# Swin blocks of a four-stage image kernel: pairs of 8x8 areas become quads, and POOL takes the subtraction of the maxima

## The chip, the cores and the metric

The kernel runs on one core of one Trainium2 chip. The metric is the device time in microseconds (us) of one execution. The engines are named as in the profile: PE is TensorE's matmul, PEld its weight load, DVE is VectorE, ACT is ScalarE, POOL is GpSimd, and SP is the queue that issues the DMAs.

## The reference, cut to what matters

Four layers follow each other on an input of 8 x 64 x 64 x 64 (images, channels, rows, columns). Layers 0 and 1 are attentions over all 4096 pixels, layer 3 is an adaptive blur; the change touches none of them. Layer 2 is what changes: a LayerNorm over the channels and two Swin blocks, the second with the image rolled by 4.

```python
def _block(x, H, W, shift, mask, ...):
    h = layernorm(x, n1g, n1b).reshape(B, H, W, Cc)
    if shift > 0: h = jnp.roll(h, (-shift, -shift), (1, 2))
    xw = ...                      # areas of 8x8 pixels, N = 64 tokens each
    q, k, v = ...                 # xw @ qw + qb, 8 heads of 8 channels
    attn = jnp.einsum('bhnd,bhmd->bhnm', q, k) + bias[None]   # + mask if shifted
    attn = jax.nn.softmax(attn, axis=-1)
    o = jnp.einsum('bhnm,bhmd->bhnd', attn, v) ...
    x = shortcut + (o @ pw + pb)
    h2 = layernorm(x, n2g, n2b)
    return x + (gelu(h2 @ f1w + f1b) @ f2w + f2b)
t = layernorm(t, pe_g, pe_b)
for i, shift in enumerate((0, 4)): t = _block(...)
```

## The kernel before

The program runs two attention stages, then `_swin` twice (plain, then shifted), then the blur. `_swin` is what the change rewrites. In the profiled execution the plain block runs from about 3700 us to 4920 us of the span, and the shifted one from about 4934 us to 6080 us.

Each image (NI = 8) is worked in four chunks (NC = 4), 32 chunks for each block. A chunk is 8 rows of the upper half of the image on partitions 0 to 63 and 8 rows of the lower half on partitions 64 to 127, 512 pixels each: eight pairs of 8x8 areas. Three stages overlap, written out by hand into one order for each engine:

- A (of the next chunk): the norms, then the matmuls for queries and keys (`L1309`) and for values (`L1318`). The plain block has two norms here (LA = 2), the shifted block one. A norm is a chain over the engines: mean (PE, `L1217`), subtract (DVE `centre`), square (ACT `squares`), sums of squares (PE, `L1223`), variance (ACT), power -1/2 (POOL `power`, `L1000`), spread over the partitions (PE, `L1234`), multiply (DVE `normal`), scale and bias (ACT `scaled`).
- B (of this chunk), for each pair: POOL multiplies the keys by a mask of the heads (`kb`, `L1012`), PE makes the scores (`L1251`), DVE adds the bias (`L1126`), takes the maxima (`L1130`) and adds their negatives (`L1134`), ACT takes the exponentials (`L1052`), PE transposes (`L1260`), ACT copies them out (`L1059`), PE multiplies by the values (`L1276`), and DVE divides by the sums (`outputs`, every second pair).
- C (of the chunk before): transpose and projection, residual, second norm, first layer of the MLP (`L1358`), Gelu (`L1080`, after a load of ACT's table) and, at the start of the next iteration (F), the second layer (`L1365`).

Every engine runs its own list in order and waits on semaphores. PE's list, with one pair a step, is the visit of C and A, `scores` of the next pair, `transposes` of this pair, `products` of the last pair. The scores of one pair are two matmuls, one for each half of the partitions: 64 rows of the array by 64 columns, 512 moving columns in fp32. Their keys tile holds all eight heads side by side, each masked to its 8 channels. The score tile `s_ps` has two banks, one for each of two pairs in flight, and so have `pt_ps`, `s1`, `s2` and `p`.

The main part is a hardware loop over the images (`Fori`), four chunks in each turn; waits inside it compare with values held in registers. The first and last iterations are written out.

## Time and profile before

| what | value |
|---|---|
| median of 3 runs (lowest, highest) | 6515.67 us (6513.88, 6518.07) |
| the profiled execution's own time | 6491.53 us |
| its span | 6489.7 us |
| mean granted TensorE clock | 0.963 of full speed |
| PE busy | 5961.9 us, 92% |
| DVE busy | 4737.1 us, 73% |
| ACT busy | 3996.4 us, 62% |
| POOL busy | 2413.5 us, 37% |
| stretch 4050 to 4350 us (plain Swin): PE, DVE, ACT, POOL busy | 282.09, 223.70, 144.62, 113.82 us of 300, granted clock 0.99 |
| stretch 5250 to 5550 us (shifted Swin): the same | 274.23, 224.72, 143.62, 101.61 us of 300, granted clock 0.98 |

PE has the largest share everywhere, above 91% in both Swin blocks. Matmuls are pipelined, so that a record overlaps its neighbour; what a group of matmuls costs PE is the distance from its start to the start of the next group, and that is how the rows below are read. Where PE sits idle, the row says in brackets for how long and for whom.

### The profile page before, as it was taken

How to read it: one execution, taken by the hardware profiler on the slowest of the kernel's cores; microseconds unless marked ns; L12 is line 12 of the kernel's file. 1: busy time of each engine (PE TensorE's matmuls, PEld its weight loads, DVE VectorE, ACT ScalarE, POOL GpSimd, SP SyncE). 2: the span in 40 equal slices, each digit the busy share in tenths (PEclk: the TensorE clock that was granted, in tenths of full speed). 3: DMA queues.
4: the chain of work that ended last, by engine and by line, in shares of the span. 5: the costliest groups of instructions: out<-in, count | busy, mean ns of one | idle time of the engine just before them, and what ended most of it. 6: DMA issues, size and time to landing. Idle time of an engine off the chain costs nothing. (4 is left out here: it accounts for less than half of the span.)

```text
span 6489.7 us, 111795 instructions
## 1 busy us (share of the span) xinstructions
PE 5961.9 (92%) x40608; PEld 2413.4 (37%) x40608; DVE 4737.1 (73%) x7803; ACT 3996.4 (62%) x4861; POOL 2413.5 (37%) x2260
## 2 busy tenths in 40 slices
PE   7999999999999789999999799999997999999576
PEld 2222222222222222222222255555553545555355
DVE  6666666666666379999999677777775777777577
ACT  4777777777777557777777544544443444444465
POOL 2566665666656511112211133333342333333100
PEclk9999999999999989999999899999998999999787
DMA  1010110101100121111110000000001111110233
GB/s 38 16 25 15 32 25 14 27 13 32 25 7 17 24 46 36 36 36 36 30 31 19 19 13 15 16 16 15 18 11 25 17 18 16 16 18 15 70 105 101
DMA packets 214466, 179.54 MB, mean 28 GB/s; under 512 B 175712, under 2 KB 178528, under 8 KB 204704
## 3 DMA queue, kind: packets, MB, share of 16 engines
q1 hardware_dynamic: 213920, 172.23, 11.7%
q8 instruction: 347, 5.69, 0.4%
q14 instruction: 199, 1.63, 0.1%
HBM read 112.78 MB, written 47.71 MB: 25 GB/s over the span
## 5 line engine op out<-in xcount | busy, mean ns | idle before, releaser
L214 POOL TENSOR_TENSOR a_sum_p<-a_sum_p,a_p 128x512 f32<-128x512 f32 x960 | 1231.7, 1283 | 732.7 <-ACT a_p L265 730.7
L265 ACT ACTIVATE a_p<-a_s_ps 128x1024 f32<-128x1024 f32 x1024 | 1042.2, 1018 | 435.1 <-PE a_s_ps L460 429.6
L714 DVE TENSOR_SCALAR_CACHE_REDUCE a_p<-a_s_ps 128x1024 f32<-128x1024 f32 x1024 | 1212.7, 1222 | 68.0 <-PE a_s_ps L778 38.4
L680 ACT ACTIVATE a_p<-a_p,a_nrow 128x4096 f32<-128x4096 f32 x256 | 949.7, 3710 | 411.6 <-DVE a_nrow L717 411.6
L473 PE MATMUL a_acc<-a_p,a_vt 128*64 128x512 f32 x4096 | 1104.2, 617 | 0.6 <-ACT a_accs L251 0.6
L790 PE MATMUL a_acc<-a_p,a_vs 128*64 128x512 f32 x4096 | 999.0, 609 | 1.1 <-ACT a_res L687 1.1
L345 DVE TENSOR_SCALAR_CACHE_REDUCE a_srow<-a_s_ps 128x1024 f32<-128x1024 f32 x512 | 626.3, 1223 | 345.8 <-PE a_s_ps L448 345.0
L1052 ACT ACTIVATE w_p<-w_s 128x512 f32<-128x512 f32 x512 | 322.4, 630 | 870.1 <-DVE w_s L1134 868.5
L355 DVE TENSOR_REDUCE a_mparts<-a_s_ps 128x1 f32<-128x1024 f32 x512 | 626.1, 1223 | 239.0 <-PE a_s_ps L448 239.0
L1012 POOL TENSOR_TENSOR w_kb<-w_k,w_hmask 128x512 f32<-128x512 f32 x512 | 565.2, 1120 | 479.7 <-PE w_s_ps L1251 319.6
L1000 POOL TENSOR_TENSOR w_rstd<-w_var,w_minus_half 128x8 f32<-128x8 f32 x160 | 261.4, 1634 | 1070.9 <-ACT w_var L1033 1070.9
L448 PE MATMUL a_s_ps<-a_ks,a_qs 96*128 96x512 f16 x2048 | 627.1, 388 | 17.7 <-DMA a_ks<-a_hb 12.9
L460 PE MATMUL a_s_ps<-a_qs,a_ks 97*128 97x512 f16 x2048 | 620.7, 385 | 2.6 <-DMA a_qs<-a_mrow 2.1
L273 ACT ACTIVATE a_srow<-a_srow,a_zb 128x1024 f32<-128x1024 f32 x512 | 583.4, 1140 | 13.7 <-DVE a_zb L353 13.7
L1251 PE MATMUL w_s_ps<-w_kb,w_q 64*64 64x512 f32 x2048 | 577.6, 630 | 0.0
L642 POOL TENSOR_TENSOR a_rz<-a_z,a_minus_one 128x1 f32<-128x1 f32 x256 | 140.5, 549 | 1124.8 <-ACT a_p L680 1124.8
L1134 DVE TENSOR_TENSOR w_s<-w_s,w_nmx 128x512 f32<-128x512 f32 x512 | 399.4, 780 | 27.7
L1126 DVE TENSOR_TENSOR w_s<-w_s_ps,w_bias 128x512 f32<-128x512 f32 x512 | 352.4, 688 | 90.3 <-PE w_s_ps L1251 81.1
L460 PEld LDWEIGHTS a_s_ps<-a_qs,a_ks 97*128 97x128 f16 x2048 | 119.0, 98 | 791.9 <-issue 698.5
L778 PE MATMUL a_s_ps<-a_qs,a_ks 32*128 32x512 f16 x2048 | 372.2, 389 | 43.4 <-DMA a_ks<-a_packed 21.2
L790 PEld LDWEIGHTS a_acc<-a_p,a_vs 128*64 128x64 f32 x4096 | 251.1, 137 | 416.2 <-issue 414.0
L473 PEld LDWEIGHTS a_acc<-a_p,a_vt 128*64 128x64 f32 x4096 | 202.6, 134 | 435.8 <-issue 423.0
(169 smaller groups left out, 7559.0 us busy)
## 6 DMA issues: line engine op xcount, KB each, us to landing
bl_s<-bl_drow SPq DMA_DIRECT2D x8, 2048.0 KB, 7.3
a_xa<-x SPq DMA_DIRECT2D x8, 1024.0 KB, 7.3
a_xr<-x SPq DMA_DIRECT2D x16, 512.0 KB, 6.8
a_rden<-a_rrow SPq DMA_DIRECT2D x64, 128.0 KB, 2.9
after_attention<-a_res SPq DMA_DIRECT2D x64, 128.0 KB, 2.4
a_xa<-after_attention SPq DMA_DIRECT2D x8, 1024.0 KB, 7.5
a_xr<-after_attention SPq DMA_DIRECT2D x16, 512.0 KB, 8.5
a_qs<-a_packed SPq DMA_DIRECT2D x32, 256.0 KB, 4.6
```

Of the source, the lines that this page charges most:

```text
L214: e.tensor_tensor(sum_p[:, y], sum_p[:, y], p[:, kt % NP, CH:UQ], ALU.add).then_inc(addp_done, 1)
L265: e.activation(p[:, kt % NP], s_ps[:, slot_b(kt)].rearrange("p a n -> p (a n)"), ACT.Exp).then_inc(exp_done, 1)
L273: e.activation(row, row, ACT.Exp, bias=zb[:, g % 2, t:t + 1], accum_out=zp[:, g % 2, t, c:c + 1])\
L345: e.tensor_scalar(srow[:, (g * ZT + t) % 2, c], piece, 1.0, None, ALU.mult, ALU.max, accum_out=mparts[:, y, t, c:c + 1]).then_inc(max_done, 1)
L355: e.reduce_max(mparts[:, y, t, c:c + 1], piece, AXX).then_inc(max_done, 1)
L448: ins = e.matmul(s_ps[:, slot_a(a), j], qs[0:96, y, q:q + 128], ks[0:96, y, k:k + CH], start=True, stop=True)
L460: ins = e.matmul(s_ps[:, slot_b(kt), j], ks[:, y, kt * 128:kt * 128 + 128], qs[:, y, q + j * CH:q + j * CH + CH], start=True, stop=True)
L473: ins = e.matmul(acc[64 * j:64 * j + 64, :], vt[:, y, kt], p[:, kt % NP, j * CH:j * CH + CH], start=kt == 0, stop=kt == KT - 1)
L680: e.activation(p[:, s], p[:, s], ACT.Exp, bias=nrow[:, s:s + 1], accum_out=z[:, s:s + 1]).then_inc(exp_done, 1)
L714: e.tensor_scalar(p[:, s, c * PW:c * PW + PW], s_ps[:, c % 2].rearrange("p a n -> p (a n)"), 1.0, None, ALU.mult, ALU.max, accum_out=nm[:, ...
L790: ins = e.matmul(acc[64 * h:64 * h + 64, b], vs[:, s], p[:, s, n * CH:n * CH + CH], start=kt == 0, stop=kt == KT - 1)
L1251: ins = e.matmul(s_ps[r, i % 2], q[r, b, i % NW], kb[r, i % 4].rearrange("p h m -> p (h m)"), start=True, stop=True)
```

## The change

`_swin` is written anew around quads. A quad is two neighbouring pairs, four areas, and a chunk has four of them (NQ = 4), so an iteration has four steps in place of eight.

- Scores. The head mask `hmask4` covers four heads: channels are split into two groups of 32 rows (`hg`), and each matmul takes 32 rows of the array, 64 columns, and 256 moving columns (four heads of 64 keys). Eight such matmuls for a quad, where there were four of 64 rows and 512 moving columns for the same two pairs. The masked keys of a quad are 512 elements a partition in one instruction, where there were two of 512.
- Softmax. The bias add and the maxima are one instruction of 1024 elements for a quad on DVE; the negated maxima are added by POOL (`subtract`) in place, between DVE and ACT; the exponential and the copy of the transposes are one instruction of 1024 elements on ACT. `s_ps` and `pt_ps` now have one buffer of two banks: the next quad's scores wait for this quad's bias add.
- Order. The visits of the stages A and C are placed anew in four steps. The Gelu is the last thing of a chunk's iteration on ACT, behind the exponentials of the next quad; the second layer is in the first step of the next iteration, behind that quad's scores and the products.
- Loops. All iterations are written out; there is no `Fori` and no wait on a register in `_swin`.

The core of the diff:

```diff
-        kb = sb("kb", [128, 4, NH, WT])
-        s1 = sb("s1", [128, 2, NH, WT])
-        s2 = sb("s2", [128, 2, NH, WT])
+        kb = sb("kb", [128, 2, 2, 4, WT])
+        p = sb("p", [128, 2, 2 * CH])
...
+            def keys(n):
+                m = n // NQ
+                if n % NQ == 0:
+                    e.wait_ge(qk_done, m * 2 + 1)
+                if n >= 2:
+                    e.wait_ge(s_done, n - 1)
+                w0 = n % NQ * 2
+                e.tensor_tensor(kb[:, n % 2], k[:, m % 2, w0:w0 + 2].unsqueeze(2).broadcast_to([128, 2, 4, WT]),
+                                hmask4[:].unsqueeze(1).unsqueeze(3).broadcast_to([128, 2, 4, WT]), ALU.mult)\
+                    .then_inc(kb_done, 1)
+
+            def subtract(n):
+                e.wait_ge(soft_done, n * 2 + 2)
+                e.tensor_tensor(p[:, n % 2].rearrange("p (h m) -> p h m", m=WT), p[:, n % 2].rearrange("p (h m) -> p h m", m=WT),
+                                nmx[:, n % 2].unsqueeze(2).broadcast_to([128, 16, WT]), ALU.add).then_inc(less_done, 1)
+
+            for it, u, a, c, f in steps():
+                n = it * NQ + u
+                if u == 2 and c is not None:
+                    power(1, c)
+                if quad(n + 2):
+                    keys(n + 2)
+                if u == 0 and a is not None and LA == 2:
+                    power(0, a * LA)
+                if quad(n + 1):
+                    subtract(n + 1)
+                if u == 1 and a is not None:
+                    power(0, a * LA + LA - 1)
...
+            def exponentials(n):
+                e.wait_ge(less_done, n + 1)
+                e.activation(p[:, n % 2], p[:, n % 2], ACT.Exp).then_inc(e_done, 1)
...
+                if quad(n):
+                    transposed(n)
...
+                if quad(n + 1):
+                    exponentials(n + 1)
+                if u == 3 and has_c:
+                    gelu(c)
...
+            def scores(n):
+                m = n // NQ
+                e.wait_ge(kb_done, n + 1)
+                if n:
+                    e.wait_ge(soft_done, (n - 1) * 2 + 1)
...
+                for r in range(2):
+                    for h in range(2):
+                        for hg in range(2):
+                            rows = slice(64 * h + 32 * hg, 64 * h + 32 * hg + 32)
+                            ins = e.matmul(s_ps[64 * h:64 * h + 64, hg, r * 256:r * 256 + 256], q[rows, m % 2, n % NQ * 2 + r],
+                                           kb[rows, n % 2, r].rearrange("p i m -> p (i m)"), start=True, stop=True)
+                ins.then_inc(s_done, 1)
...
+                if u == 3 and has_a:
+                    values(a)
+                if quad(n + 1):
+                    maxima(n + 1)
```

PE, the end of one iteration in the middle of the plain block and the start of the next. Before (`L1358` is the first layer, `L1251` scores, `L1260` transposes, `L1276` products, `L1365` the second layer):

```order
L1358 MATMUL w_lin_c<-w_h,w_w 128x512
L1358 MATMUL w_lin_a<-w_h,w_w 128x512
L1247 REGISTER_ALU
L1251 MATMUL w_s_ps<-w_kb,w_q 64x512 x2
L1256 REGISTER_ALU
L1260 MATMUL w_pt_ps<-w_ident,w_p 128x128 x4
L1276 MATMUL w_o_ps<-w_v,w_pt 64x18 x8
L1364 REGISTER_ALU
L1365 MATMUL w_lin_c<-w_g,w_w 64x512
```

And of the kernel changed, from the values (`L1284`) of the last step to the same layer (`L1320`); `L1232` is scores, `L1256` products, `L1241` transposes, `L1315` the first layer, `L1201` a mean, `L1207` the sums of squares:

```order
L1284 MATMUL w_lin_a<-w_wv,w_hw 64x64 x32
L1256 MATMUL w_o_ps<-w_v,w_pt 64x18 x16
L1241 MATMUL w_pt_ps<-w_ident,w_p 128x128 x8
L1315 MATMUL w_lin_c<-w_h,w_w 128x512
L1315 MATMUL w_lin_a<-w_h,w_w 128x512
L1201 MATMUL w_lin_a<-w_x,w_mean_w 128x512
L1232 MATMUL w_s_ps<-w_kb,w_q 64x256 x8
L1256 MATMUL w_o_ps<-w_v,w_pt 64x18 x16
L1207 MATMUL w_lin_a<-w_half_w,w_sq 128x2 x4
L1320 MATMUL w_lin_c<-w_g,w_w 64x512 x2
```

Between the two layers of the MLP stood the scores, transposes and products of one pair; now there stand a mean, the scores of a quad, the products of a quad and the sums of squares (in the shifted block only the scores and the products).

ACT, the same place. Before (`L1052` is the exponential, `L1059` the copy of the transposes, `L1080` the Gelu with its table load):

```order
L1045 ACTIVATE w_h<-w_xn,w_cols 128x512
L1049 REGISTER_ALU
L1052 ACTIVATE w_p<-w_s 128x512
L1057 REGISTER_ALU
L1059 ACTIVATE w_pt<-w_pt_ps 128x512
L1079 REGISTER_ALU
L1080 ACT_TABLE_LOAD
L1080 ACTIVATE w_g<-w_lin_c,w_cols 128x512
L1080 ACTIVATE w_g<-w_lin_a,w_cols 128x512
```

And now (`L1028` exponential, `L1034` copy, `L1045` Gelu, `L1008` the square of the next chunk's norm, `L1012` its variance):

```order
L1034 ACTIVATE w_pt<-w_pt_ps 128x1024
L1028 ACTIVATE w_p<-w_p 128x1024
L1045 ACT_TABLE_LOAD
L1045 ACTIVATE w_g<-w_lin_c,w_cols 128x512
L1045 ACTIVATE w_g<-w_lin_a,w_cols 128x512
L1008 ACTIVATE w_sq<-w_xc 128x512
L1012 ACTIVATE w_var<-w_lin_a 128x8
L1034 ACTIVATE w_pt<-w_pt_ps 128x1024
```

The exponential ahead of the Gelu is now that of a whole quad, the one whose scores were made in the same step, and the copy stands ahead of it and no longer between it and the table load.

## Rows read from the trace of the kernel before

**Rows 1.** Waits of PE in both Swin blocks: us in total, times, longest.

```profile
PE w_lin_c L1365 <- ACT w_g L1080: 64.0, 52, 1.3
PE w_lin_c L1365 <- issue: 39.3, 12, 3.8
```

**Rows 2.** Timeline of PE, one chunk of the shifted block: start, us busy, operation.

```profile
5311.89 0.66 PE L1260 MATMUL w_pt_ps<-w_ident,w_p 128*128 128x128 f32 x4
5312.47 0.65 PE L1276 MATMUL w_o_ps<-w_v,w_pt 128*64 128x18 f32 x16
5313.05 1.12 PE L1217 MATMUL w_lin_c<-w_x,w_mean_w 128*128 128x512 f32 x2
5314.11 1.07 PE L1251 MATMUL w_s_ps<-w_kb,w_q 64*64 64x512 f32 x4
5315.11 1.05 PE L1223 MATMUL w_lin_a<-w_half_w,w_sq 128*128 128x2 f32 x8
...
5319.16 1.09 PE L1234 MATMUL w_lin_a<-w_ident,w_rstd 128*64 128x128 f32 x16
5320.18 0.65 PE L1260 MATMUL w_pt_ps<-w_ident,w_p 128*128 128x128 f32 x4
...
5322.26 1.98 PE L1309 MATMUL w_lin_a<-w_hw,w_wqk 128*128 128x512 f32 x4
5324.17 1.08 PE L1251 MATMUL w_s_ps<-w_kb,w_q 64*64 64x512 f32 x4
...
5326.34 1.73 PE L1318 MATMUL w_lin_a<-w_wv,w_hw 64*64 64x64 f32 x58
```

**Rows 3.** Timeline of PE, second layers that begin a turn of the loop.

```profile
4688.41 1.07 PE L1365 MATMUL w_lin_c<-w_g,w_w 128*64 128x512 f32 x3 [3.06 <-issue]
...
5160.50 1.22 PE L1365 MATMUL w_lin_c<-w_g,w_w 128*64 128x512 f32 x2 [3.12 <-issue]
...
5852.15 1.18 PE L1365 MATMUL w_lin_c<-w_g,w_w 128*64 128x512 f32 x4 [3.04 <-issue]
```

**Rows 4.** Busy time by stretch, from just behind one such second layer.

```profile
core 0: us, PE busy (x) PEld busy (x) DVE busy (x) ACT busy (x) POOL busy (x), PEclk, DMA share, GB/s
4098.80:4102.20 3.40, 3.40 (x7) 0.74 (x6) 1.44 (x2) 0.67 (x2) 0.00 (x0) 0.51 0.29 66
```

**Rows 5.** Timeline of PE over the same place.

```profile
4097.67 1.19 PE L1365 MATMUL w_lin_c<-w_g,w_w 128*64 128x512 f32 x4 [3.03 <-issue]
4098.79 2.03 PE L1217 MATMUL w_lin_a<-w_x,w_mean_w 128*128 128x512 f32 x2
4100.75 1.82 PE L1251 MATMUL w_s_ps<-w_kb,w_q 64*64 64x512 f32 x4
```

**Rows 6.** Single lines: count, ns of one as least/median/most, first and last start.

```profile
L1134 DVE TENSOR_TENSOR w_s<-w_s,w_nmx x512: 691/692/1399, 3738.7 to 6044.7; 128x512 f32<-128x512 f32 x171
L1012 POOL TENSOR_TENSOR w_kb<-w_k,w_hmask x512: 1036/1042/1492, 3734.9 to 6038.8; 128x512 f32<-128x512 f32 x171
L635 POOL TENSOR_TENSOR a_lb<-a_raw,a_hb x8: 2123/2140/2145, 2268.4 to 3386.7; 128x1024 f16<-128x1024 f32 x8
L355 DVE TENSOR_REDUCE a_mparts<-a_s_ps x512: 1209/1224/1227, 47.3 to 2169.6; 128x1 f32<-128x1024 f32 x171
L265 ACT ACTIVATE a_p<-a_s_ps x1024: 996/1023/1036, 104.9 to 2227.9; 128x1024 f32<-128x1024 f32 x171
L1193 DVE TENSOR_TENSOR w_v<-w_lin_a,w_vb x256: 405/423/431, 3735.2 to 6015.7; 64x256 f32<-64x256 f32 x128
L1080 ACT ACTIVATE w_g<-w_lin_c,w_cols x64: 687/687/687, 3802.8 to 6066.7; 128x512 f32<-128x512 f32 x64
L1080 ACT ACT_TABLE_LOAD  x62: 1283/1283/1283, 3801.5 to 6046.6; - x62
```

**Rows 7.** Timeline: matmuls on parts of the array's rows.

```profile
2501.72 0.74 PE L778 MATMUL a_s_ps<-a_qs,a_ks 32*128 32x512 f16 x4
...
4237.94 0.69 PE L1358 MATMUL w_lin_c<-w_h,w_w 64*128 64x512 f32 x1
4237.95 0.69 PE L1358 MATMUL w_lin_a<-w_h,w_w 64*128 64x512 f32 x1
```

More of the change, by code:

```diff
@@ L838, in _swin @@
     NW = 8
+    NQ = 4
     NH, HD, WT = 8, 8, 64
@@ L848, in _swin @@
     NCHUNK = NI * NC
-    LATE_A, LATE_C = (3, 4) if shifted else (1,), (1,)
+    NQUAD = NCHUNK * NQ
     with ExitStack() as ctx:
@@ new lines, in _ @@
+            for it, u, a, c, f in steps():
+                n = it * NQ + u
+                has_a, has_c = a is not None, c is not None
+                if u == 0 and has_a and LA == 2:
+                    first_mean(a)
+                if quad(n + 1):
+                    scores(n + 1)
+                if u == 1 and has_c:
+                    projection(c)
+                if u == 1 and has_a:
+                    if LA == 2:
+                        second_mean(a)
+                    else:
+                        first_mean(a)
+                if u == 2 and has_a:
+                    spread(0, a * LA + LA - 1)
+                if u == 3 and has_a:
+                    values(a)
+                if quad(n - 1):
+                    products(n - 1)
+                if u == 0 and has_a and LA == 2:
+                    square_sums(0, a * LA)
+                if u == 1 and has_c:
+                    third_mean(c)
+                if u == 2 and has_c:
+                    square_sums(1, c)
+                if u == 0 and f is not None:
+                    second_layer(f)
+                if u == 1 and has_a:
+                    square_sums(0, a * LA + LA - 1)
+                if u == 2 and has_a:
+                    query_key(a)
+                if quad(n):
+                    transposes(n)
+                if u == 0 and has_a and LA == 2:
+                    spread(0, a * LA)
+                if u == 0 and has_c:
+                    turn_o(c)
+                if u == 2 and has_c:
+                    spread(1, c)
+                if u == 3 and has_c:
+                    hidden(c)
```

498 lines of the change are left out of this document (209 added, 289 removed).

## The prediction

> **What bounds the kernel now.** I read the busy shares first (PE 92%, and 274 to 282 us of every 300 us in the Swin blocks), then who PE waits for there, then the timeline of PE through one chunk. The only code that changes is the Swin block, twice 32 chunks. PE is the bound in it: its groups follow each other without a gap, and the waits worth naming are all at the second layer of the MLP, 64.0 us in 52 waits for the Gelu and 39.3 us in 12 waits at the turn of the loop [rows 1]. So the time of a chunk is PE's list plus one hole.
>
> From start to start PE pays (I use letters below): transposes of a pair 0.58 us (T), products of a pair 0.58 (P), a mean 1.06 (M), scores of a pair 1.00 (S), sums of squares about 0.95 (Q), a spread 1.02 (R), queries and keys 1.91 (K), values about 1.6 (V) [rows 2]. Projection (J) about 1.0, first layer (H) 1.06, transposes of the output (O) 0.5 and second layer (F) 1.1 [rows 5, 7]; J and O are taken like a spread and a T of one pair.
>
> A chunk now takes, from the first second layer of a turn to another such: plain block (4688.41 - 4097.67) / 16 = 36.9 us, shifted block (5852.15 - 5160.50) / 20 = 34.6 us [rows 3, 5]. These are the numbers to beat.
>
> **The change part by part, for one chunk.**
>
> Scores. Eight matmuls of 32 rows and 256 moving columns. If the four row groups run at once, a quad streams 2 x 256 columns where two pairs streamed 2 x 512. The trace shows both halves of this: two fp32 matmuls on different row halves, same 128 columns, start 0.01 us apart and each take 0.69 us, and four of 32 rows are through in 0.74 us, less than twice the length of one pair [rows 7]. Bounds: 1.0 us (four at once) and about 2.0 us (two at once, what two pairs cost today). I take 1.05 a quad, half of the 2.00 now: -3.8 us a chunk on PE. The Trainium skill ("TensorE: Matmul & The Clock Gate", Part 3) gives 3.07 times for four row tiles of K = 32; by that, as an estimate, a quad is 4 x 0.43 x 2 / 3.07 = 1.1 us, and the sum would move by 3 us. The trace has no four fp32 tiles at once.
>
> Transposes and products of a quad. The same matmuls, but half as many changes from one kind of group to the next: 8 transposes 1.02, 16 products 1.07, against 1.16 and 1.16. That is -0.9 us a chunk. Bounds: 0 and -1.
>
> DVE. It loses the subtraction, 8 x 0.69 us or more, and joins the other two into instructions of 1024 elements at 1.22 us, as the maxima of line L355 take [rows 6]: 8 x 2.1 = 16.5 us becomes 4 x 2.44 = 9.8 us. DVE has been 75% busy and falls to about 65%; it wasn't the bound, so this is worth nothing by itself.
>
> POOL. Masked keys halve (four of 1.04 us), and the subtraction of 1024 elements comes in. By the masked keys, which have the same form (one operand repeated along the rows), it is 2 x 1.04 = 2.08 us; a POOL operation on 1024 elements with two full operands took 2.14 us [rows 6]. I take 2.08; bounds 1.2 (DVE's own price) and 2.98 (twice the longest masked keys, 1.49, which ran beside DVE's L1134). POOL's sum for a chunk is 4 x 3.1 + 2 or 3 powers of 1.63 = 16 to 17 us of some 32: not the bound, but it now stands in the path from scores to exponential.
>
> The Trainium skill speaks against this move ("GPSIMD Engine Reference", 4.1 Engine selection): elementwise work with two inputs belongs on VectorE, GpSimd being about twice slower. The rows agree (1.04 against 0.69 us). By its ratio the subtraction is, as an estimate, 1.96 x 1.22 = 2.4 us. A second rule ("SBUF — State Buffer", SBUF: two separate sides) has DVE with two SBUF inputs and POOL exclude each other; L1134 with its most of 1399 ns is what that looks like [rows 6], and the change takes just this partner away, which is why I do not stretch POOL.
>
> The hole at the second layer is where the gain is lost. In the last step of a chunk DVE does bias add, then the four value adds, then the maxima. Counted from V's start: value adds over at +3.1 (they cannot end before V's second half plus 2 x 0.42), maxima 1.22, subtraction on POOL 2.08, exponential 1.05, table load 1.28, Gelu 0.69 + 0.6 [rows 6], five hand-overs of about 0.06: F can start at +10.3 us. Queued on ACT behind the waiting exponential are just table load and Gelu, and in the plain block the squares of the next norm too. In that time PE has V 1.6, P 1.07, T 1.02, H 1.06, S 1.05, P 1.07 = 6.9 us to do in the shifted block: a hole of 3.4 us. In the plain block M is added (1.06), but Q must wait for squares (0.63) behind the Gelu and runs ahead of F: F at +11.9, work 8.9, hole 3.0. The hole today is 1.25 us ("longest 1.3" [rows 1]).
>
> From F to the next V start, PE's list: F, T, O = 2.6; then S, J, M, P, M, Q, T = 7.2 and 0.2 for J waiting on ACT's copy; then S, R, P, Q, K, T, R = 8.1 and 0.6 for R waiting on a power that POOL starts behind its subtraction; then S 1.05: 19.7 us. POOL's keys for the next chunk wait for K's result and hold the subtraction behind them until about 7.7 us into that step, but its exponential is needed only in the step after, some 1 us later than it comes. The plain block adds R 1.0 and about 0.2. So a chunk is 10.3 + 19.7 = 30.0 us (shifted) and 11.9 + 20.9 = 32.8 us (plain).
>
> The clock. Each hole of 3.0 to 3.1 us at the turn of the loop is followed by 3.4 us at 0.51 of the clock, that is at the 1.2 GHz level [rows 3, 4], in which a mean takes 2.03 instead of 1.12 and scores 1.82 instead of 1.07 [rows 2, 5]: 1.6 us lost, once in four chunks. With a hole as long in every chunk I expect it every time: +1.6 us, on F and T, which are on the path. Bounds: 0 and 3.2 (two such stretches). So 31.6 and 34.4 us a chunk.
>
> Loops. Written out, the turn's extra hole (3.0 against 1.25) and its slow clock are gone; both are inside the 36.9 and 34.6. The other stages of this program are written out and PE has no waits for issue in them worth naming, so the code being longer costs nothing; if it did, it would show as waits for "issue".
>
> Ends. The first and last quads of a block are latency-bound, and a quad's chain is longer than a pair's (1024-element steps plus POOL: about 9.8 against 5.4 us). Front, end and the A and F parts alone: +12 us a block, an estimate; bounds 4 and 20.
>
> Sum: 32 x (36.9 - 34.4) + 32 x (34.6 - 31.6) - 24 = 80 + 96 - 24 = 152 us saved. Against the profiled execution's own 6491.5 us (span 6489.7) that is 6340 us; that execution was 24 us below the median of the runs, and on the median it is 6515.7 - 152 = 6364 us.
>
> **The rivals.**
>
> A. Only two of the four row groups work at once (those of different columns). Then a quad's scores cost 2.0 us. Of four in a chunk three lie on the path, the fourth falls into the hole: +0.95 x 3 x 64 = +182 us, 6546 us, slower. It decides against the change from 1.8 us a quad on. For it: nothing in the trace has two 32-row tiles on the same 64 columns in fp32. Against it: two row halves on the same columns do overlap, into different banks, as here [rows 7].
>
> B. The slow clock lasts longer: the products with 18 columns ahead of the hole, and the transposes behind it, move little, and shorter scores make the whole list lighter. A second stretch of 3.4 us in each chunk: +1.6 x 64 = +102 us, 6466 us.
>
> C. The clock stays up: the hole is shorter than I think or falls so that nothing follows; most holes of 1.25 us today have no such consequence. -102 us, 6262 us.
>
> D. The subtraction is as slow as its upper bound: +0.9 us in each hole, 64 x 0.9 = +58 us, 6422 us.
>
> **How the numbers follow.** Forecast (with D's milder forms) 0.47, A 0.10, B 0.22, C 0.12, D 0.05, the rest (an order that blocks somewhere I have not seen, +150 us and more) 0.04. A run of this kernel can be told from no change from about 0.2%, 13 us, on. Faster: 0.47 + 0.22 + 0.12 + 0.05 = 0.86, less 0.04 for bad ends of B: 0.82. Slower: A and the rest, 0.14. Same: 0.04. The range reaches from C (6262) to somewhat beyond B: 6260 to 6500; above it lie A and the rest, 0.14, and a little lies below.
>
> **What would show it.** Scores: groups of 16 records spaced 1.05 us to the next group, and not 2.0. Subtraction: 2.1 us median on POOL. The hole: a wait of PE for the Gelu of about 3 us, 64 times, 190 us in total, with maxima, POOL, exponential, table load and Gelu end to end ahead of it. The clock: about 0.9 in the Swin stretches against 0.98 now, with mean and score matmuls of double length behind each hole. DVE's wait for PE grows. The distance from one second layer to the next: 34.4 and 31.6 us. It is wrong if PE waits longer somewhere else than at the second layer, or if the attention or blur stages move by more than their usual scatter.

## The result, and the profile after

| | before | after |
|---|---|---|
| median of 4 runs each, same chip (lowest, highest of after) | 6514.77 us | 6311.47 us (6304.36, 6317.24) |
| ratio, with its 95% interval | | 0.9689 [0.9672, 0.9706] |
| the profiled execution's own time, its span | 6491.53, 6489.7 us | 6317.24, 6315.4 us |
| mean granted TensorE clock | 0.963 | 0.938 |

The change makes the kernel 203 us faster by the medians, where 152 had been forecast. Between the two profiled executions it is 174 us. The profiled execution of before was an unusually quick one: its 6491.53 us lie under all its others (6506.81 us and more).

The first matmul of the Swin blocks starts at 3708.3 us in the trace of before and at 3720.1 us in that of after. Nothing ahead of it was changed, and over the twelve traces of this document it starts between 3707.1 and 3720.3 us, so these 11.8 us are scatter. From there to the last second layer (5896.1 us now, 6067.5 before) the two blocks take 2176 us and took 2359: 183 us less. That is the number to lay beside the forecast of 152.

The page of after, its shares and its clock in 40 slices of 158 us (the Swin blocks are slices 24 to 38):

```profile
PE 5716.3 (91%) x42656; PEld 2516.1 (40%) x42656; DVE 4276.7 (68%) x6781; ACT 3940.2 (62%) x4349; POOL 2592.3 (41%) x2260
PEclk9999999999999979999999988898897999999687
```

PE has lost 246 us of busy time, DVE 460, and POOL has gained 179. PE still has the largest share, but the clock row (tenths of full speed) dips in the Swin slices. The windows of the two blocks say it in numbers. A row has the stretch and its length in us, the busy time of PE, PEld, DVE, ACT and POOL, the granted clock, and the share and GB/s of the DMA:

```profile
3750.00:4750.00 1000.00, 906.09 (x11348) 625.15 (x11345) 582.54 (x875) 489.02 (x632) 479.98 (x322) 0.89 0.07 16
4950.00:5750.00 800.00, 702.99 (x9591) 486.13 (x9589) 488.66 (x735) 406.98 (x497) 389.63 (x264) 0.95 0.13 19
```

The same windows before:

```profile
3750.00:4750.00 1000.00, 939.12 (x9751) 533.66 (x9750) 741.48 (x1255) 483.37 (x813) 376.08 (x300) 0.98 0.06 16
4950.00:5750.00 800.00, 731.98 (x7659) 404.66 (x7656) 594.18 (x1015) 371.67 (x613) 276.37 (x234) 0.97 0.10 16
```

PE was busy 94% of the first stretch at a clock of 0.98; now it is busy 91% of it, at 0.89. So it idles more and is slower while it works.

What PE waits for in both blocks (us in total, times, longest), where [rows 1] had 64.0 and 39.3 us at the second layer:

```profile
PE w_lin_c L1320 <- ACT w_g L1045: 93.1, 34, 2.9
PE w_lin_a L1207 <- ACT w_sq L1008: 76.0, 36, 2.4
PE w_lin_a L1217 <- POOL w_rstd L969: 53.3, 66, 2.1
```

By a hole I mean idle time of PE that is longer than the hand-over between engines. The large one stands once in nearly every chunk. In the shifted block it is ahead of the second layer, 2.9 us, 30 times. In the plain block it is ahead of the sums of squares, 2.4 us, 28 times: they stand in PE's list before the second layer, their squares stand on ACT behind the Gelu, and once they have run the Gelu is long done. The third row is the power of the norm. It stands behind the subtraction on POOL, but that isn't what holds it, as the next rows show.

PE through one chunk of the shifted block, from second layer to second layer:

```profile
5299.99 1.71 PE L1320 MATMUL w_lin_c<-w_g,w_w 128*64 128x512 f32 x4 [2.91 <-ACT w_g L1045]
5301.63 1.97 PE L1241 MATMUL w_pt_ps<-w_ident,w_p 128*128 128x128 f32 x8
5303.39 0.77 PE L1293 MATMUL w_lin_c<-w_ident,w_o 128*128 128x128 f32 x4
5304.09 1.09 PE L1232 MATMUL w_s_ps<-w_kb,w_q 32*64 32x256 f32 x16
5305.20 1.08 PE L1301 MATMUL w_lin_c<-w_ot,w_wp 128*64 128x256 f32 x8
...
5312.90 1.09 PE L1217 MATMUL w_lin_a<-w_ident,w_rstd 128*64 128x128 f32 x16 [0.72 <-POOL w_rstd L969]
...
5319.52 1.09 PE L1232 MATMUL w_s_ps<-w_kb,w_q 32*64 32x256 f32 x16
5320.55 1.91 PE L1284 MATMUL w_lin_a<-w_wv,w_hw 64*64 64x64 f32 x64
...
5330.55 1.54 PE L1320 MATMUL w_lin_c<-w_g,w_w 128*64 128x512 f32 x4 [2.90 <-ACT w_g L1045]
```

The scores of a quad cost 1.03 us (5319.52 to 5320.55). Behind the hole the second layer takes 1.64 us to the next group and the transposes 1.76, where the transposes cost 1.00 elsewhere (5310.09 to 5311.09): the clock. The window of just that stretch reads 0.55:

```profile
5301.00:5304.00 3.00, 3.00 (x14) 2.29 (x12) 0.75 (x1) 0.36 (x1) 0.92 (x1) 0.55 0.10 15
```

The power that the spread at 5312.90 waits for, and what stands ahead of it on POOL and ACT:

```profile
5309.34 1.90 POOL L986 TENSOR_TENSOR w_p<-w_p,w_nmx 128x1024 f32<-128x1024 f32 x1 [7.42 <-DVE w_nmx L1116]
5310.92 0.16 ACT L1012 ACTIVATE w_var<-w_lin_a 128x8 f32<-128x8 f32 x1
5311.21 1.64 POOL L969 TENSOR_TENSOR w_rstd<-w_var,w_minus_half 128x8 f32<-128x8 f32 x1
```

The subtraction ends at 5311.24, but the variance, which the power needs, ends at 5311.08 only. So POOL's order costs the power 0.1 us at most, and not the 0.72 us that PE waits.

The chain that ends in the second layer at 5330.55, on the other engines:

```profile
5321.83 1.77 DVE L1155 TENSOR_TENSOR w_v<-w_lin_a,w_vb 64x256 f32<-64x256 f32 x4
5323.63 1.22 DVE L1116 TENSOR_REDUCE w_nmx<-w_p 128x16 f32<-128x1024 f32 x1
5324.93 1.90 POOL L986 TENSOR_TENSOR w_p<-w_p,w_nmx 128x1024 f32<-128x1024 f32 x1 [3.27 <-DVE w_nmx L1116]
5326.86 1.06 ACT L1028 ACTIVATE w_p<-w_p 128x1024 f32<-128x1024 f32 x1 [1.28 <-POOL w_p L986]
5327.94 1.28 ACT L1045 ACT_TABLE_LOAD   x1
5329.23 0.69 ACT L1045 ACTIVATE w_g<-w_lin_c,w_cols 128x512 f32<-128x512 f32 x1
```

Each begins within 0.1 us of the end of the one above it: value adds, maxima, subtraction, exponential, table load, Gelu. The first layer, which the Gelu needs, was done at 5325.6, more than three us before the Gelu began. What holds the Gelu is its place in ACT's list, not its input.

Plain block, behind its hole:

```profile
4198.92 1.87 PE L1207 MATMUL w_lin_a<-w_half_w,w_sq 128*128 128x2 f32 x8 [2.36 <-ACT w_sq L1008]
4200.72 1.97 PE L1320 MATMUL w_lin_c<-w_g,w_w 128*64 128x512 f32 x4
4202.62 1.97 PE L1241 MATMUL w_pt_ps<-w_ident,w_p 128*128 128x128 f32 x8
4204.52 1.13 PE L1217 MATMUL w_lin_a<-w_ident,w_rstd 128*64 128x128 f32 x16
```

Three groups run slowly here: 5.60 us to the start of the spread, at a granted clock of 0.50 (4199.0 to 4204.5), for what takes 2.95 us at full clock (fill3, below).

The spacing of the second layers, read from the start of each of the 64, is the measure for all that follows. The means are over the first 28 spacings of the plain block and the first 29 of the shifted one; the last two or three of a block lack stages and are shorter. The clock is read over 3750 to 4750 us and 4950 to 5650 us (to 5750 in before and after). Beside the kernels before and after, the table has the experiments:

| kernel | median us | ratio to before, 95% | spacing plain, mean | shifted, mean | clock plain, shifted |
|---|---|---|---|---|---|
| before | 6514.77 | 1 | 36.78 | 34.43 | 0.98, 0.97 |
| after | 6311.47 | 0.9689 [0.9672, 0.9706] | 34.18 | 30.54 | 0.89, 0.95 |
| pairs_unrolled | 6496.00 | 0.9959 [0.9937, 0.9982] | 37.34 | 34.22 | 0.96, 0.96 |
| pairs_fill1 | 6459.53 | 0.9915 [0.9899, 0.9932] | 35.88 | 34.11 | 1.00, 0.98 |
| fill3 | 6208.84 | 0.9528 [0.9501, 0.9555] | 32.11 | 29.36 | 0.98, 0.99 |
| rows64 | 6389.50 | 0.9805 [0.9789, 0.9821] | 35.75 | 31.82 | 0.93, 0.97 |
| dve_subtract | 6465.75 | 0.9915 [0.9888, 0.9941] | 36.00 | 34.04 | 0.88, 0.85 |
| power_first | 6426.48 | 0.9859 [0.9843, 0.9876] | 36.70 | 32.03 | 0.87, 0.91 |
| gelu_first | 6240.17 | 0.9570 [0.9545, 0.9595] | 34.15 | 28.61 | 0.90, 0.98 |
| order3 | 6241.58 | 0.9570 [0.9554, 0.9586] | 34.12 | 30.37 | 0.90, 0.95 |
| order2 | 6143.92 | 0.9423 [0.9400, 0.9445] | 30.78 | 28.61 | 0.95, 0.98 |
| order2_fill | 6134.34 | 0.9407 [0.9386, 0.9429] | 30.78 | 28.44 | 0.95, 0.99 |

There are about 31 spacings in a block, so a difference of 1 us in one column is about 31 us of time. The medians come from several chips; before was run beside each group of experiments and had 6515 to 6521 us. Two of the eight executions of pairs_unrolled took 7793 and 22430 us, for a cause that isn't known, and its median and ratio are those of the other six. The spacings of before are from its quick execution, so those of its others must be a little longer on the mean.

### The profile page after: what moved, and what is told of

Same layout as the page of the kernel before. It is cut to its first block and busy times, and to the rows that moved or that the text cites. A ratio compares the mean times of both kernels' runs of the same rounds, so it can differ in the third digit from the quotient of the medians.

```text
span 6315.4 us, 106258 instructions
## 1 busy us (share of the span) xinstructions
PE 5716.3 (91%) x42656; PEld 2516.1 (40%) x42656; DVE 4276.7 (68%) x6781; ACT 3940.2 (62%) x4349; POOL 2592.3 (41%) x2260
## 3 DMA queue, kind: packets, MB, share of 16 engines
q14 instruction: 153, 1.25, 0.1%
## 5 line engine op out<-in xcount | busy, mean ns | idle before, releaser
L714 DVE TENSOR_SCALAR_CACHE_REDUCE a_p<-a_s_ps 128x1024 f32<-128x1024 f32 x1024 | 1211.2, 1222 | 63.2 <-PE a_s_ps L778 35.9
L986 POOL TENSOR_TENSOR w_p<-w_p,w_nmx 128x1024 f32<-128x1024 f32 x256 | 486.6, 1901 | 685.5 <-DVE w_nmx L1116 685.5
L1034 ACT ACTIVATE w_pt<-w_pt_ps 128x1024 f32<-128x1024 f32 x256 | 261.9, 1023 | 545.2 <-PE w_pt_ps L1241 538.3
L1109 DVE TENSOR_TENSOR w_p<-w_s_ps,w_bias 128x1024 f32<-128x1024 f32 x256 | 313.4, 1224 | 316.0 <-PE w_s_ps L1232 315.9
L1028 ACT ACTIVATE w_p<-w_p 128x1024 f32<-128x1024 f32 x256 | 269.1, 1051 | 107.0 <-POOL w_p L986 106.3
L1241 PE MATMUL w_pt_ps<-w_ident,w_p 128*128 128x128 f32 x2048 | 326.4, 311 | 7.5 <-ACT w_p L1028 7.5
```

Source lines behind the costliest of these rows:

```text
L714: e.tensor_scalar(p[:, s, c * PW:c * PW + PW], s_ps[:, c % 2].rearrange("p a n -> p (a n)"), 1.0, None, ALU.mult, ALU.max, accum_out=nm[:, ...
L986: e.tensor_tensor(p[:, n % 2].rearrange("p (h m) -> p h m", m=WT), p[:, n % 2].rearrange("p (h m) -> p h m", m=WT), nmx[:, n % 2].unsqueez ...
```

## The experiments

### Loops alone: pairs_unrolled

The kernel before with its loops written out, pairs and order unchanged.

```diff
-            with e.Fori(0, NI - 1) as im:
+            for im in range(NI - 1):
                 for f in range(NC):
-                    iteration(e.snap(im * NC + (f + 2)), im, (f + 2) % NC, "ABCF")
+                    iteration(im * NC + (f + 2), im, (f + 2) % NC, "ABCF")
```

> The kernel before with its two image loops written out, all else as before. Two theories for the 203 us that the change gained on the medians. Theory 1 (work): the loops are worth what their turns show in the trace of before: a hole of 3.04 instead of 1.25 us and a slow clock behind it, once in four chunks, so the chunks fall from 36.9 to about 36.0 us and from 34.6 to about 33.5 us: 64 to 70 us saved, some 6447 us; the other 135 us are the quads. Theory 2 (loops): register waits and loop turns cost more in an execution without the profiler than in the profiled one (which was 23 us below the median): 90 us or more saved, under 6425 us, and the quads are worth about 110 us.

Measured: 19 us by the medians, 12 to 41 us by the interval of the ratio; neither theory's 64 us and more. The two profiled executions don't show even that: pairs_unrolled's is 6 us the longer one, as before's was a quick one. The hole at the turn of the loop is gone, but the gain isn't what its removal promises. In the plain block 25 of 31 spacings are now 37.3 to 37.5 us, where 17 of 31 were at 35.9 to 36.0 before; a chunk without a slow stretch takes 35.88. The extra 1.65 us is slow clock behind an ordinary hole of 1.25 us:

```profile
4325.81 2.43 PE L1365 MATMUL w_lin_c<-w_g,w_w 128*64 128x512 f32 x4 [1.25 <-ACT w_g L1080]
4328.17 1.99 PE L1217 MATMUL w_lin_a<-w_x,w_mean_w 128*128 128x512 f32 x2
```

So writing out the loops removed one long hole in four chunks, and the clock took most of it back. That it is the clock and not the longer code is what the next run shows.

### Loops with the clock kept up: pairs_fill1

The same, with one matmul whose result nobody uses, 128 rows and 512 columns, in the hole ahead of the second layer.

```diff
                     if "F" in stages and i == 0:
+                        if "B" in stages:
+                            for _ in range(1):
+                                e.matmul(pt_ps[:, 0], mean_w[:], rel[:].rearrange("p h m -> p (h m)"), start=True, stop=True)
```

> The kernel before with its loops written out and one more matmul of 128 rows and 512 columns, not used by anything, ahead of the second layer, in the hole of 1.25 us. Written out alone, the plain chunks stood at 37.53 us with a slow stretch in each, where the chunks of before without one took 35.96. Theory 1 (the slow clock took back what the loops gave): the clock stays up, 35.9 and 33.4 us a chunk, 64 to 90 us under the written-out kernel: 6410 to 6440 us. Rival (the long spacing has another cause, such as the fetch of the longer code): no gain or some us slower, 6495 to 6510 us.

Measured: about 36 us under pairs_unrolled, less than expected, but where it acts it acts wholly: the plain spacings are 35.88 but for the last two, and the clock of the plain block is 1.00. In the shifted block it does nothing: 14 of the first 29 spacings are 34.8 us or more in both runs, the others 33.4. There the slow stretch doesn't stand behind the hole but in the middle of a chunk, and PE isn't idle ahead of it:

```profile
5080.34 1.97 PE L1251 MATMUL w_s_ps<-w_kb,w_q 64*64 64x512 f32 x4
```

These are scores of a pair at 1.9 us in place of 1.0; the granted clock from 5080.4 to 5083.8 us is 0.55. Ahead of them transposes, products (18 columns) and sums of squares (2 columns) follow each other without a gap. Loops and one filler together are 57 us against before. The rest of the 203 us comes with the quads.

### The clock in the kernel after: fill3

```diff
+                if u == 0 and f is not None and quad(n - 1) and quad(n):
+                    for b in range(3):
+                        e.matmul(pt_ps[:, b % 2], mean_w[:], rel[:].rearrange("p h m -> p (h m)"), start=True, stop=True)
```

> The changed kernel with three more matmuls of 128 rows and 512 columns in the first step of a chunk, behind the products and ahead of the wait for the Gelu; their results are not used. They fill the hole with about 3.1 us of work. Theory 1 (the slow clock behind the hole costs 1.6 us a chunk, as 29.05 against 30.68 us between second layers suggests): the clock stays up, the second layer starts up to 0.7 us later (plain) or 0.2 us (shifted), and the kernel gains 0.9 to 1.4 us a chunk: 6220 to 6255 us. Rival (what is slow behind the hole costs nothing, since the next wait for POOL or ACT takes it up): the added work delays the second layer and the kernel is 10 to 40 us slower than the changed one, 6320 to 6350 us.

Measured: 103 us under after, theory 1 and somewhat more than it. The spacing of the shifted block falls from 30.68 to 29.06 us in nearly every chunk, that of the plain block from 34.14 to 31.69 in most (21; in 7 others a slow stretch turns up at queries and keys). The stretch behind the place where the hole was, shifted block, in fill3:

```profile
5296.00:5299.00 3.00, 3.00 (x32) 1.79 (x28) 0.75 (x1) 1.20 (x2) 1.60 (x2) 1.00 0.05 8
```

and the place of the hole in the plain block, where PE starts the values at 4149.34:

```profile
4157.43 2.84 PE L1345 MATMUL w_pt_ps<-w_rel,w_mean_w 128*128 128x512 f32 x6
4160.10 0.95 PE L1207 MATMUL w_lin_a<-w_half_w,w_sq 128*128 128x2 f32 x8
...
4163.05 1.09 PE L1217 MATMUL w_lin_a<-w_ident,w_rstd 128*64 128x128 f32 x16
```

So the slow stretch behind the hole costs 1.6 us a chunk in the shifted block, as predicted. In the plain block the spacing falls by 2.45 us, and the stretch costs somewhat more than that. Sums of squares, second layer and transposes take 2.95 us here and 5.60 in after, 2.65 us more, and the three fillers hold up the sums of squares by 0.2 us: they start 10.76 us behind the values here, and 10.52 in after. Three groups and not two run in the slow stretch of the plain block.

### The score tiles alone: rows64

Quads as in after, but scores with 64 rows and 512 moving columns; the masked keys double to 1024 elements on POOL, which goes with it and wasn't tried apart.

```diff
-        kb = sb("kb", [128, 2, 2, 4, WT])
+        kb = sb("kb", [128, 2, 2, NH, WT])
...
-                        for hg in range(2):
-                            rows = slice(64 * h + 32 * hg, 64 * h + 32 * hg + 32)
-                            ins = e.matmul(s_ps[64 * h:64 * h + 64, hg, r * 256:r * 256 + 256], ...)
+                        rows = slice(64 * h, 64 * h + 64)
+                        ins = e.matmul(s_ps[rows, r], q[rows, ...], kb[rows, ...], start=True, stop=True)
```

> The changed kernel with the score tiles of before in its quads: 64 rows of the array, 512 moving columns, four matmuls a quad, and masked keys of 1024 elements on POOL. All else as in the changed kernel. Theory 1 (four 32-row matmuls run at once, 1.02 us a quad instead of about 2.0): +0.95 us for each of the three score groups on the path and 0.86 us more on POOL for each quad, 2.9 to 4 us a chunk: 6500 to 6570 us, that is, the 32-row tiles carry nearly all of the gain. Rival (PE is not the bound between the holes; the fourth group and part of the others fall into waits): 1 to 2 us a chunk, 6375 to 6440 us.

Measured: 78 us over after, within what the rival expected. PE in the shifted block (some line numbers are one lower here):

```profile
5312.86 1.94 PE L1231 MATMUL w_s_ps<-w_kb,w_q 64*64 64x512 f32 x8
5314.73 1.09 PE L1217 MATMUL w_lin_a<-w_ident,w_rstd 128*64 128x128 f32 x16
...
5333.38 1.08 PE L1319 MATMUL w_lin_c<-w_g,w_w 128*64 128x512 f32 x4 [2.18 <-ACT w_g L1045]
```

A quad's scores cost 1.87 us against 1.02. Four times the difference is 3.4 us a chunk, but a chunk without slow clock is 30.86 against 29.06 us, only 1.8 longer. The rest is time in which PE waited anyway: the wait of the spread for the power (0.72 us) is gone, and the hole is 2.18 in place of 2.90. The 32-row tiles halve PE's score work, and half of that turns into waiting.

### Who subtracts: dve_subtract

The same instruction, taken out of POOL's list and put into DVE's, directly behind the maxima.

```diff
-                if quad(n + 1):
-                    subtract(n + 1)
...
                     maxima(n + 1)
+                    subtract(n + 1)
```

> The changed kernel with the subtraction of the maxima on DVE, straight behind the maxima, in place of POOL; all else the same. Theory 1 (POOL's 1.90 us and its hand-over stand in the path of the hole): DVE does it in 1.22 us, the hole shrinks by 0.7 us and the wait for the power (0.72 us a chunk) goes: 0.7 to 1.4 us a chunk, 6220 to 6265 us. Rival (DVE's queue is what counts: 1.22 us more in each step push outputs, centre and normal back, and so the hand-overs to PE): slower than the changed kernel, 6320 to 6400 us.

Measured: 154 us over after, slower than any of the expectations allowed for. The instruction itself is shorter (1.22 against 1.90 us), and the hole at the second layer is too (1.94 against 2.90). What it costs is elsewhere. A wait of PE, from 3750 to 5700 us:

```profile
PE w_lin_a L1216 <- POOL w_rstd L969: 102.9, 55, 2.2
```

and, in the shifted block:

```profile
5326.25 1.22 DVE L1114 TENSOR_TENSOR w_p<-w_p,w_nmx 128x1024 f32<-128x1024 f32 x1
5327.89 0.68 DVE L1087 TENSOR_TENSOR w_xc<-w_x,w_lin_c 128x512 f32<-128x512 f32 x1
5328.60 0.63 ACT L1001 ACTIVATE w_sq<-w_xc 128x512 f32<-128x512 f32 x1 [2.85 <-DVE w_xc L1087]
5329.13 0.16 ACT L1005 ACTIVATE w_var<-w_lin_a 128x8 f32<-128x8 f32 x1
...
5329.37 1.63 POOL L969 TENSOR_TENSOR w_rstd<-w_var,w_minus_half 128x8 f32<-128x8 f32 x1 [14.36 <-ACT w_var L1005]
...
5331.06 1.38 PE L1216 MATMUL w_lin_a<-w_ident,w_rstd 128*64 128x128 f32 x16 [1.92 <-POOL w_rstd L969]
5334.00 1.87 PE L1206 MATMUL w_lin_c<-w_half_w,w_sq 128*128 128x2 f32 x8
```

On DVE the subtraction stands ahead of the centring of the second norm. The squares of that norm wait for the centring, and behind them in ACT's list stands the variance of the first norm, on which the power rests. So the power, which no longer has a subtraction ahead of it on POOL, comes later all the same, and the spread waits 1.92 us where it waited 0.72. That wait has its own slow stretch behind it: products 1.85 us, sums of squares 1.87, and queries and keys 3.36 where after has 1.96. Two slow stretches in a chunk are what rival B priced, but here each has a hole of its own, which B didn't have. That POOL takes the subtraction is worth 154 us here, though POOL takes longer over it.

### The power ahead of the subtraction: power_first

```diff
-                if quad(n + 1):
-                    subtract(n + 1)
                 if u == 1 and a is not None:
                     power(0, a * LA + LA - 1)
+                if quad(n + 1):
+                    subtract(n + 1)
```

> The changed kernel with POOL's order turned in the second step of a chunk: the power of the next chunk's norm ahead of the subtraction. The trace of the changed kernel has PE waiting 0.72 us for that power in every chunk. Theory 1 (PE's list is the path there): that wait goes, 0.7 us a chunk, 45 us, 6266 us. Rival (the chunk's spacing is held by the slow clock, as it was in the plain block of three kernels at 34.13 us whatever their holes): nothing in the plain block, 0.7 us in the shifted, about 6290 us.

Measured: 115 us over after. Neither theory had this. Both took POOL's order for the cause of the wait, and the trace of after already speaks against that: the power starts 0.13 us behind the end of the variance, so POOL's order can't hold it up for longer.

```profile
5331.23 1.06 ACT L1028 ACTIVATE w_p<-w_p 128x1024 f32<-128x1024 f32 x1 [2.49 <-POOL w_p L986]
...
5332.19 0.80 ACT L1023 ACTIVATE w_hw<-w_xn,w_cols 128x512 f32<-128x512 f32 x1
5333.04 2.91 PE L1275 MATMUL w_lin_a<-w_hw,w_wqk 128*128 128x512 f32 x4 [0.69 <-ACT w_hw L1023]
```

The spread still waits 0.68 us. But the subtraction is later, so is its exponential, and behind that in ACT's list waits the scaling of the norm, on which the queries and keys rest: a new wait of 0.69 us, and 2.91 us for a group that costs 1.96. The new order gains 0.04 us of waiting and adds 0.69.

### The Gelu ahead of the exponential: gelu_first

```diff
-                if quad(n + 1):
-                    exponentials(n + 1)
                 if u == 3 and has_c:
                     gelu(c)
+                if quad(n + 1):
+                    exponentials(n + 1)
```

> The changed kernel with ACT's order turned at one place: in the last step of a chunk the Gelu stands ahead of the next quad's exponential and no longer behind it. Theory 1: the hole at the second layer (2.9 us shifted, 2.36 us plain) is the chain of value adds, maxima, POOL's subtraction and the exponential in front of the Gelu; with the Gelu ahead it shrinks to about 0.5 to 1.3 us, the slow clock behind it goes, and a chunk falls by 3 to 4.5 us: 6030 to 6120 us. Rival: the hole only moves to the transposes, which need that exponential behind a second table load (1.28 us): 0.5 to 1.5 us a chunk gained, 6215 to 6280 us, and PE then waits for the exponential at the transposes.

Measured: 71 us under after, which is the rival's range. The gain is in the shifted block (28.61 against 30.54, 56 us from its first to its last second layer), where PE now waits 0.57 us for the Gelu and 1.29 us for the exponential at the transposes. The chunks of the plain block didn't move, 34.15: their hole was never the Gelu's. PE waits there for the squares, and these now stand behind the exponential in place of the Gelu (3750 to 5700 us):

```profile
PE w_lin_a L1207 <- ACT w_sq L1008: 74.0, 34, 2.4
```

### Both blocks, and the power too: order2 and order3

order2 moves the Gelu as gelu_first does, and puts the squares of the plain block's first norm ahead of that exponential too; the variance stays behind it. order3 is order2 with the power moved as in power_first.

```diff
                     squares(0, a * LA)
+                    if quad(n):
+                        exponentials(n)
                     variance(0, a * LA)
...
-                if quad(n + 1):
-                    exponentials(n + 1)
                 if u == 3 and has_c:
                     gelu(c)
+                if quad(n + 1) and not (u == 3 and LA == 2 and it + 1 < NCHUNK - 1):
+                    exponentials(n + 1)
```

> The changed kernel with three changes of order: the Gelu ahead of the exponential, in the plain block the squares of the next chunk's first norm ahead of it too, and the power ahead of the subtraction. Theory 1: the hole in the plain block was the squares behind the exponential, since it stayed at 2.4 us with the Gelu moved alone; without it and without the slow clock behind it a plain chunk falls from 34.1 to about 29 us and a shifted one from 30.7 to about 27.5 us: 6030 to 6080 us. Rival (holes move to the exponential at the transposes, and the slow clock with them): 6140 to 6200 us.

> The changed kernel with the Gelu ahead of the exponential, and in the plain block the squares of the next chunk's first norm ahead of it too; POOL's order as in the changed kernel, since the power ahead of the subtraction made the exponential late for the scaling behind it on ACT (a new wait of 0.70 us at queries and keys, with a slow stretch there). Theory 1: no hole is left in the plain block, its chunks leave 34.13 us for about 29 us, the shifted block stays at 28.6 us on the mean as with the Gelu moved alone: 6070 to 6110 us. Rival (the shorter list of PE is light enough that the slow clock finds another place in every chunk): 6150 to 6230 us.

Measured: order3, at 6241.58 us, is slower than either of its expectations and level with gelu_first, because its power brings the wait at queries and keys that power_first had:

```profile
PE w_lin_a L1277 <- ACT w_hw L1023: 41.7, 59, 1.6
```

A slow stretch stands behind that wait (queries and keys 3.57 us in the plain block, where order2 has 1.80). order2, without the moved power, is 168 us under after, between its two expectations. The place where the plain block had its hole:

```profile
4323.80 1.05 PE L1209 MATMUL w_lin_a<-w_half_w,w_sq 128*128 128x2 f32 x8
4324.79 1.08 PE L1322 MATMUL w_lin_c<-w_g,w_w 128*64 128x512 f32 x4
4326.17 1.97 PE L1243 MATMUL w_pt_ps<-w_ident,w_p 128*128 128x128 f32 x8 [0.31 <-ACT w_p L1028]
4328.07 1.78 PE L1219 MATMUL w_lin_a<-w_ident,w_rstd 128*64 128x128 f32 x16
```

The hole is gone there; 0.31 us for the exponential that was moved back is left. The slow stretch is still there, 1.6 us over the transposes and the spread, behind the light products (18 columns) and sums of squares (2 columns). So in the plain block, too, it comes without a large hole.

### order2 with a filler in the shifted block: order2_fill

order2 with one unused matmul of the same kind ahead of the second layer, in the shifted block alone.

> As order2, and in the shifted block one unused matmul of 128 rows and 512 columns ahead of the second layer, where PE waits 1.3 us for the exponential at the transposes anyway. Theory 1: every shifted chunk stands at 28.1 us, none at 29.4: 10 to 20 us under order2. Rival (the matmul delays the second layer and all behind it): 5 to 25 us above order2.

Measured: 6134.34 us, 10 us under order2; the intervals of the two ratios overlap, so that it is faster isn't shown. Theory 1 had no slow chunk left: of 11 at about 29.4 us in the shifted block there are now 6, at 29.77, with the slow stretch at queries and keys. It is 177 us under after and 380 us under before, and of the kernels run it has the lowest time. Its unused matmul does no work that the result needs; order2 has the gain without it.

## Why the prediction was right, point by point

**Scores.** Taken 1.05 us a quad, measured 1.02 to 1.03. In the trace four matmul records start within 0.02 us of each other, as one for each row group would, and the next four 0.27 us after the first. So all four row groups run at once, and rival A falls. The prediction's estimate from the 3.07 times of the Trainium skill ("TensorE: Matmul & The Clock Gate", Part 3) was 1.1 us, and the trace comes near it. By that estimate the sum would have moved by about 10 us and not by the 3 that the prediction says, since three such groups of a chunk are on the path. That -3.8 us on PE's list is worth only about 1.8 a chunk in time (rows64) is a thing that the prediction had in its sum, as a longer hole, without saying how much of the gain that takes.

**Transposes and products.** Taken 1.02 and 1.07, measured 0.97 to 1.02 and 0.99 to 1.05.

**Subtraction.** Taken 2.08 us, measured 1.90: 1024 elements cost less than twice 512 (1.04). The doubling put this term 0.18 us too high. All 256 lie between 1898 and 1904 ns, so nothing stretches them:

```profile
L986 POOL TENSOR_TENSOR w_p<-w_p,w_nmx x256: 1898/1901/1904, 3754.6 to 5864.8; 128x1024 f32<-128x1024 f32 x128
```

The longest of the masked keys, which read SBUF on POOL too, fell from 1.49 us before to 1.04 in after, and is 1.35 in dve_subtract, where DVE subtracts again. The Trainium skill ("SBUF — State Buffer", SBUF: two separate sides) has a DVE operation with two SBUF inputs and a GpSimd operation that reads SBUF exclude each other, and the trace is in line with it: but for the making of the bias at the start, the subtraction was the only instruction of DVE in the two blocks with both inputs in SBUF.

The other rule of the Trainium skill, that elementwise work with two inputs belongs on VectorE, being about twice slower on GpSimd ("GPSIMD Engine Reference", 4.1 Engine selection), has the right sign for the instruction: 1.90 against 1.22 us, which is 1.55 times and not twice. Following it would have made this kernel 154 us slower (dve_subtract).

**The hole.** Shifted block: start of values to second layer taken as 10.3 us, measured 10.0 (5320.55 to 5330.55), with the parts end to end as described; hole 3.4 taken, 2.9 measured: 0.3 from the shorter chain, 0.2 from PE's work beside it, 7.1 us and not 6.9. Plain block: 3.0 taken, 2.4 measured. The prediction named the sums of squares as what waits there and still expected "a wait of PE for the Gelu of about 3 us, 64 times". It is 34 times for the Gelu and 36 for the squares, 169 us together where 190 were expected. By its own last sign ("wrong if PE waits longer somewhere else than at the second layer") the prediction fails in the plain block: PE waits 66 us for the squares there, in 28 waits. gelu_first shows what that slip cost in an edit: nothing gained in the plain block.

**The rest of the list.** Second layer to the next start of values: 20.56 us in the shifted block, 19.05 without the slow clock (fill3), against 19.7. Of the 0.7, 0.1 is the wait of the projection for ACT's copy (taken as 0.2; the scores ahead of it take 1.11 us, not 1.03), and the rest is a few hundredths for each of the 18 groups. The wait for the power is 0.72, taken as 0.6: nearly the right size for the wrong reason, since the prediction put it down to the subtraction ahead of the power on POOL, and what comes late is the variance on ACT.

**The clock.** It reads 0.89 and 0.95 in the two blocks, where about 0.9 was expected. That a hole in each chunk would be followed by a slow stretch in nearly each chunk was right, and fill3 shows that the filled hole mostly has none. Its price was taken as 1.6 us for both blocks. It is 1.6 in the shifted block and about 2.7 in the plain one, where sums of squares, second layer and transposes run at about half speed. This term was mis-sized: the price was read from one place in the kernel before [rows 5] and carried to the plain block without asking which groups would lie behind the hole there.

**A chunk.** Forecast 31.6 (shifted) and 34.4 us (plain), measured 30.54 and 34.18 on the mean. The sum by the prediction's own form is then 32 x (36.9 - 34.18) + 32 x (34.6 - 30.54) = 87 + 130 = 217 us, against its 176. The plain block came out right by two errors that cancel: its list and hole were 1.35 us shorter than forecast (32.8 against an estimated 31.45, which is fill3's 31.69 less the 0.24 that the fillers add), its slow clock 1.1 us dearer. That much is luck.

**Loops.** The prediction took the turn's hole and its slow clock as gone. The hole is; the slow clock isn't gone with it, as pairs_unrolled shows. This didn't hurt the sum, since the slow stretch of each chunk was counted anew.

**Ends.** Taken as -24 us. The blocks as a whole gained 183 us where the form above gives 217 for full chunks, so the ends took 34 us, within the bounds given (8 to 40).

**Between forecast and result.** 152 us against 203 by the medians is 51: 41 from the spacings and -10 from the ends make 31, which is 183 for the Swin blocks in place of 152. The other 20 lie between the traces and the medians: the profiled execution of before was 23 us under its median, that of after 6 over. Where the other executions spend that isn't seen, and it stays open. The start of the blocks and the time behind them (422 and 419 us) moved by no more than the scatter of the twelve traces.

**Rivals.** B (a second slow stretch) did not happen in after, but did in dve_subtract, power_first and order3: the kernel was one wait away from it. C (the clock stays up, 6262 us) is what fill3 made, at 6209. D, the subtraction at its upper bound, is excluded by its row.

**Where the gain comes from.** Loops alone 19 us. The 32-row tiles, with the smaller masked keys, 78 us within the quads. The subtraction on POOL 154 us within the quads. These don't add up to 203, since each is measured with the others in place, and the kernel loses at the same time: the Gelu's and the squares' place behind a whole quad's exponential costs 168 us (order2). Without slow clock a chunk went from 35.88 to 31.69 us (plain) and from 33.38 to 29.06 (shifted), pairs_unrolled and pairs_fill1 against fill3: 4.2 and 4.3 us. What of it the larger softmax instructions brought by themselves wasn't tried apart, so that part of the cause is argued and not shown.

## What to carry to other kernels

Look at each hole of the busiest engine twice: for its length, and for which groups run behind it at half clock; here the second cost 1.6 us behind a hole of 2.9 and about 2.7 us behind one of 2.4. The clock also falls without a hole, so filling holes doesn't keep it up everywhere. When an operation is given to another engine, ask what stands behind it in both lists: the longer instruction on the idler engine won by 154 us. And where a wait is named for an engine's result, read back whether that engine was waiting for its input or was just made to do something else first, and look at when the input was there: order2, a few lines in another order, was worth 168 us against the 203 of the rewrite, and power_first lost 115 by moving an operation that its place didn't hold up.

## What the runs showed of the hardware that was not expected

- Eight fp32 matmuls of 32 rows, 64 columns and 256 moving columns are through in 1.02 us, four with 64 rows and 512 moving columns in 1.87 us (rows64): a factor of 1.83 for work in four row groups.
- The slow clock comes without a long hole, and without any: in the shifted block of pairs_unrolled and pairs_fill1 it stands in half of the chunks behind work without a gap. In the plain block of pairs_unrolled it stands behind holes of 1.25 us in 25 of 31 plain chunks, with light products ahead; in order2 behind 0.31 us of idle time, with light products and sums of squares ahead. In before, holes of 1.25 us mostly had no such stretch behind them. What tells these cases apart was not settled.
- One unused matmul in that hole of 1.25 us kept the clock at 1.00 in the whole plain block (pairs_fill1), and changed nothing in the shifted one. An engine kept busy for nothing was worth about 36 us there, and 103 us with three of them in after.
- The plain spacing of 34.13 to 34.15 us appears in after, gelu_first and order3, whose lists differ. In order3 the plain block waits for neither Gelu nor squares, and the same length is made of other parts: from the sums of squares ahead of the queries and keys to the end of the spread behind them PE takes 8.56 us, where after takes 4.70. That the lengths agree may be chance. Its profiled execution was also 51 us above its median, so its row in the table is less sure than the others.
